# A normalised 3x3 convolution with low-rank factors: the factors' loads moved from SyncE's queue to ScalarE's, and ten idle TensorE products for eight

## The chip, the cores and the metric

The kernel runs on the 8 cores of one Trainium2 chip, one image of the batch to each core, with no traffic between cores. The metric is the device time of the slowest core in microseconds: 185.69 is the median of three runs before the change (185.56 to 186.05).

## The reference, cut to what matters

Each image is 256 channels of 80 x 80, in fp32.

```
W  = W0 + 2 * lora_B @ lora_A          # 256 x 256 x 3 x 3, rank 8 (the reference runs both convolutions)
n  = group_norm(x, 32 groups of 8 channels, eps 1e-5)
out = x + conv3x3(n, W, padding 1)
```

Before the convolution can start, the kernel needs the mean and variance of each group over the whole image, and the merged filter.

## The kernel before

Channels lie on the 128 partitions in two blocks (c = 0 and 1). The convolution is computed as a one-dimensional Winograd transform over rows: tiles of 4 output rows, 6 transform points, 3 taps along the columns. Image and filter are each split in a high and a low fp16 part, and TensorE multiplies high x high, low x high and high x low. The 6 points, in pairs and over two halves of the image, are six units; lines 1133 to 1205 run them one after the other on TensorE as 882 products (line 1121 issues every one).

What goes ahead of that is the head, about the first 29 us, and the change lies there:

- **SyncE** issues the loads on its own DMA queue in this order: the first 20 image rows of block 0 (`load_x(0, range(1))`, line 353; called x0 below), then, after a wait for `zeros_ready` (GpSimd's memset of the second factor's place, line 388), the three transfers of the low-rank factors (lines 355 to 358), then the other four pieces of block 0 (line 360; x1 to x4, 20, 20, 10 and 10 rows), the filter in four parts (line 362) and block 1 of the image (line 363).
- **TensorE** runs 16 products on zeros (line 1082, idle products), waits for all three factor transfers (line 1084), and computes ten factor products in fp32 with 16 rows (line 1103; two passes each), which are the low-rank term of the filter. After the first six of them (`SUMS_BEHIND`) two small products add the group sums of block 0 (line 1089). They need the statistics of the whole block. The last four factor products follow, then a product that adds squares of the filter and the factors (line 1108, for the fp16 scale), then eight idle products once three parts of the filter are merged (line 1113), then the convolution.
- **ScalarE** loads its table (line 585), takes statistics of x0 (lines 459, 464), sums of squares of the factors (line 469), statistics of x2, later sums of squares of the four filter parts (line 476), and scales and rounds the filter (line 606 on).
- **VectorE** takes statistics of x1, x3 and x4 (line 719), combines them (line 754), normalises, merges the factor products into the filter (line 693) and finds the filter's scale (lines 823 to 839).

The order on every engine is written out by hand, with semaphores between engines.

```
WARM_BANK, WARM_PRODUCTS, WARM_COLS = 6, 8, 256
...
            pe.wait_ge(lora_loaded, 3 * 16)
...
            pe.wait_ge(merged, 3)
            for _ in range(WARM_PRODUCTS):
                nc.tensor.matmul(ps[:, WARM_BANK, 0:WARM_COLS], warm[:, 0:P], warm[:, P:], start=True, stop=True)
```

Of the kernel before, what the change touches and what calls it, by code (L numbers as in the profile page):

```python
# [26 lines left out]
CH, H, W = 256, 80, 80  # L27
NC = CH // P
TAPS = 3
TAP_COLS = TAPS * CH  # L30
MERGES = (TAPS * TAPS + 1) // 2
LORA_PART = 8
LORA_B = TAPS * TAPS * CH
# [5 lines left out]
SUMS_BEHIND = 6  # L39
MERGE_ORDER = ((0, 0), (0, 1), (0, 3), (1, 3), (1, 4), (0, 4), (0, 2), (1, 0), (1, 1), (1, 2))  # L40

WARM_BANK, WARM_PRODUCTS, WARM_COLS = 6, 8, 256
EARLY_BANK, EARLY_PRODUCTS = 7, 16
W_PARTS = ((0, 6), (6, 9))
TILE_ROWS = 4
# [10 lines left out]
RANK = 8  # L56
# [36 lines left out]
QUARTERS = 4  # L93
# [33 lines left out]
def build(nc, x, w0t, lora_t, out):  # L127
# [3 lines left out]
    with ExitStack() as ctx:  # L131
# [3 lines left out]
        def sem(name):  # L135
            return ctx.enter_context(nc.semaphore(name))
# [51 lines left out]
        lora = prod[0:2 * RANK, 0].rearrange("p j n -> p (j n)")  # L188
# [8 lines left out]
        lora_loaded = sem("lora_loaded")  # L197
# [8 lines left out]
        zeros_ready = sem("zeros_ready")  # L206
# [129 lines left out]
        @block.sync  # L336
        def _(sp):
            def load_w(c):
                for part, (t0, t1) in enumerate(W_PARTS):
                    sp.dma_start(w_full[:, c, t0:t1, :], w0t[c * P:(c + 1) * P, t0:t1, :]  # L340
                                 ).then_inc(w_loaded[c][part], 16)

            def load_x(c, which=range(QUARTERS + 1)):


                for n, (half, slot_row, r0, r1) in enumerate(((0, 1, 0, 20), (0, 21, 20, 40), (1, 1, 40, 60),
                                                              (1, 21, 60, 70), (1, 31, 70, 80))):
                    if n not in which:
                        continue
                    sp.dma_start(xs[:, half, c, slot_row:slot_row + r1 - r0, :].rearrange("p h w -> p (h w)"),  # L350
                                 x_v[c, :, r0 * W:r1 * W]).then_inc(x_loaded[c][n], 16)

            load_x(0, range(1))
            sp.wait_ge(zeros_ready, 1)
            sp.dma_start(lora[0:RANK, 0:LORA_B + CH], lora_t.rearrange("r t n -> r (t n)")).then_inc(lora_loaded, 16)  # L355
            sp.dma_start(lora[RANK:2 * RANK, 0:LORA_PART * CH],  # L356
                         lora_t[:, 1:1 + LORA_PART, :].rearrange("r t n -> r (t n)")).then_inc(lora_loaded, 16)
            sp.dma_start(lora[RANK:2 * RANK, LORA_B + CH:LORA_B + 2 * CH], lora_t[:, TAPS * TAPS, :]
                         ).then_inc(lora_loaded, 16)
            load_x(0, range(1, QUARTERS + 1))  # L360
            for c in range(NC):
                load_w(c)
            load_x(1)

            def store(half, c):
                sp.dma_start(out_v[c, :, half * HALF_ROWS * W:(half + 1) * HALF_ROWS * W],
                             xs[:, half, c, 1:HALF_ROWS + 1, :].rearrange("p h w -> p (h w)")
                             ).then_inc(stored, 16)


            sp.wait_ge(y_done, Y_B0)
            for c in range(NC):
                store(0, c)

            sp.wait_ge(y_done, Y_LAST + 2 * TILE_ROWS)
            store(1, 0)

            last_out = out_v[1, :, HALF_ROWS * W:H * W].rearrange("p (t n) -> p t n", t=HALF_TILES)
            last_rows = xs[:, 1, 1, 1:HALF_ROWS + 1, :].rearrange("p (t r) w -> p t (r w)", r=TILE_ROWS)
            for g, (t0, t1, _) in enumerate(LAST_GROUPS):  # L380
                sp.wait_ge(y_done, Y_LAST + TILE_ROWS * (PRODS + 1 + g))
                sp.dma_start(last_out[:, t0:t1, :], last_rows[:, t0:t1, :]).then_inc(stored, 16)

            sp.wait_ge(stored, 16 * (NC + 1 + len(LAST_GROUPS)))
# [67 lines left out]
        def _(act):  # L452
# [61 lines left out]
            def scale_near(s, c):  # L514

                half, pair = UNITS[s]
                near, _, scalar = BASE_ROWS[pair]
                act.wait_ge(t_ready, done(s - 1, c))
                nc.scalar.activation(both_points(common[:, c]), two_rows(half, c, near, tiles_of(None)),  # L519
                                     ACT.Identity, scale=scalar).then_inc(near_scaled, 1)  # L520
# [60 lines left out]
                                         bias=bias[:, SHARE_OF[j], co:co + 1]).then_inc(prod_ready, 1)  # L581


            act.wait_ge(consts_ready, CONSTS)
            nc.scalar.activation(root_first[:], eps_tiny[:], ACT.Sqrt)
            act.wait_ge(tables_ready, len(MEAN_SHARES) + NJ + 2 * TILE_ROWS)
# [642 lines left out]
```

## Time and profile before

| | us |
|---|---|
| median of the three runs | 185.69 |
| the profiled execution, slowest core | 185.7 |
| its span, first to last instruction (core 5) | 183.5 |
| spans of the eight cores | 182.0 to 183.5 |
| TensorE busy in the span | 171.8 (94%) |
| VectorE busy | 155.1 (85%) |
| ScalarE busy | 95.5 (52%) |
| HBM read over the span | 9.07 MB |

2.2 us of the execution lie outside the span of its slowest core. A busy TensorE is not TensorE at its peak: its products overlap, and their ends are modelled. In a timeline a row gives start, time covered, engine, line, operation and count, and in brackets the idle time ahead of it with what ended it.

### The profile page before, as it was taken

What the parts mean: (1) busy time and instruction counts of PE and PEld (TensorE: products, weight loads), DVE (VectorE), ACT (ScalarE), POOL (GpSimd) and SP (SyncE); (2) the same over time, 40 slices, a digit from 0 to 9 for tenths busy, and PEclk for the clock granted to TensorE, in tenths of its full rate; (3) what the DMA queues carried; (4) which work ended last, traced back from release to release, by engine and by line L of the source; (5) the groups of instructions that cost most, each with busy time, mean ns of one, the idle gap of its engine ahead of it and who ended that gap; (6) DMA issues with size and microseconds to landing.
All of it is one profiled execution on the core that took longest, in us unless ns stands there. A gap on an engine that the chain in (4) does not pass through costs nothing.

```text
span 183.5 us, 2374 instructions; the slowest of 8 cores (182.0 to 183.5 us)
## 1 busy us (share of the span) xinstructions
PE 171.8 (94%) x932; PEld 96.9 (53%) x932; DVE 155.1 (85%) x200; ACT 95.5 (52%) x103; POOL 18.4 (10%) x54
## 2 busy tenths in 40 slices
PE   7199899999999999999999999999999999999980
PEld 4133444554555555555555555555555555555570
DVE  3045699999989999989999999998699993988982
ACT  3496898989869759926895196210821022000000
POOL 5000001100200500303060007000000000000000
PEclk9955555999999999999999999999999999999999
DMA  5999998000090394095479803990000098000826
GB/s 170 228 304 322 319 333 287 20 2 0 0 167 8 60 196 88 7 173 103 78 97 159 105 0 53 162 145 2 0 0 0 4 405 310 0 4 0 357 84 274
DMA packets 9514, 23.04 MB, mean 126 GB/s; under 512 B 520, under 2 KB 5648, under 8 KB 9104
## 3 DMA queue, kind: packets, MB, share of 16 engines
q0 software_dynamic: 6576, 7.28, 26.2%
q1 hardware_dynamic: 2928, 15.62, 25.2%
q8 instruction: 7, 0.11, 0.2%
q14 instruction: 3, 0.02, 0.0%
HBM read 9.07 MB, written 6.55 MB: 85 GB/s over the span
## 4 chain that ended last, share of the span: by engine, by line
PE 87%; DMA 4%; DVE 3%; ACT 2%; issue 1%; SPq 0%; POOL 0%; DVEq 0%; POOLq 0%
PE ps L1121 78%; PE ps L1103 9%; DMA prod<-lora_dram 4%; DVE xs L1074 2%; ACT prod L552 2%; PE ps L1089 1%; PE ps L1108 0%; POOL prod L388 0%; ACT w_hi L606 0%; SPq L355 0%; DVEq L131 0%; SPq L356 0%; DVE lora_bound L827 0%; DVE w_inverse L837 0%; DVE w_bound L831 0%
## 5 line engine op out<-in xcount | busy, mean ns | idle before, releaser
L1121 PE MATMUL ps<-u,w_hi 128*128 128x395 f16 (+3 forms) x588 | 104.4, 333 | 0.5 <-ACT w_hi L606 0.3
L1121 PEld LDWEIGHTS ps<-u,w_hi 128*128 128x128 f16 x588 | 57.4, 99 | 43.2 <-issue 1.5
L1121 PE MATMUL ps<-u,w_lo 128*128 128x395 f16 (+3 forms) x294 | 53.6, 329 | 0.0
L1121 PEld LDWEIGHTS ps<-u,w_lo 128*128 128x128 f16 x294 | 28.6, 98 | 20.2
L908 DVE SCALAR_TENSOR_TENSOR u<-t_rows,row_scale,u 128x1600 f16<-128x1600 f32 (+1 forms) x15 | 22.9, 1546 | 3.4 <-ACT u L534 2.5
L580 ACT ACTIVATE prod<-ps,bias,evac_scale 128x800 f32<-128x800 f32 x12 | 11.8, 1014 | 25.4 <-PE ps L1121 25.4
L534 ACT ACTIVATE u<-t_rows,row_scale 128x1600 f16<-128x1600 f32 (+1 forms) x13 | 18.4, 1421 | 3.6 <-DVE t_rows L887 1.8
L1103 PE MATMUL ps<-prod 16*128 16x512 f32 (+1 forms) x20 | 16.2, 994 | 4.0 <-DMA prod<-lora_dram 4.0
L719 DVE BATCH_NORM_STATS2 stats<-xs 128x6 f32<-128x400 f32 x16 | 8.1, 564 | 9.8 <-DMA xs<-x_dram 9.8
L869 DVE SCALAR_TENSOR_TENSOR common<-xs 128x1600 f32<-128x1600 f32 (+2 forms) x13 | 15.3, 1178 | 0.2 <-ACT xs L489 0.2
L1103 PEld LDWEIGHTS ps<-prod 16*128 16x128 f32 (+1 forms) x20 | 6.1, 325 | 12.2 <-issue 5.7
L489 ACT ACTIVATE xs<-xs,neg_mean 128x1600 f32<-128x1600 f32 (+4 forms) x7 | 10.7, 1542 | 3.2 <-DVE neg_mean L758 2.3
L578 ACT ACTIVATE prod<-ps,evac_scale 128x800 f32<-128x800 f32 x4 | 3.7, 922 | 14.4 <-PE ps L1121 14.4
L934 DVE SCALAR_TENSOR_TENSOR xs<-prod,xs 128x800 f32<-128x800 f32 x12 | 11.1, 983 | 0.0
L966 DVE TENSOR_TENSOR xs<-prod,xs 128x1600 f32<-128x1600 f32 x6 | 10.7, 1818 | 0.1
L1074 DVE SCALAR_TENSOR_TENSOR xs<-ps,evac_scale,xs 128x400 f32<-128x400 f32 (+2 forms) x20 | 9.4, 542 | 0.8 <-PE ps L1121 0.8
L1064 DVE SCALAR_TENSOR_TENSOR xs<-ps,evac_scale,xs 128x800 f32<-128x800 f32 x8 | 7.9, 1045 | 1.6 <-PE ps L1121 1.5
L442 POOL DMA_DIRECT2D common<-xs x4 | 6.8, 1832 | 21.5 <-ACT common L519 21.5
L894 DVE SCALAR_TENSOR_TENSOR t_rows<-common 128x800 f32<-128x800 f32 x8 | 7.9, 987 | 0.8 <-DMA common<-xs 0.7
L887 DVE SCALAR_TENSOR_TENSOR t_rows<-xs,common 128x400 f32<-128x400 f32 (+2 forms) x9 | 8.1, 897 | 0.3
L897 DVE SCALAR_TENSOR_TENSOR t_rows<-common 128x800 f32<-128x800 f32 x8 | 7.9, 982 | 0.0
L845 DVE SCALAR_TENSOR_TENSOR w_lo<-w_full,w_scale,w_hi 128x768 f16<-128x768 f32 x8 | 7.7, 1008 | 0.0
(102 smaller groups left out, 124.1 us busy)
## 6 DMA issues: line engine op xcount, KB each, us to landing
xs<-x_dram SPq DMA_DIRECT2D x6, 800.0 KB, 14.2
out_dram<-xs SPq DMA_DIRECT2D x3, 1600.0 KB, 6.0
common<-xs POOLq DMA_DIRECT2D x4, 800.0 KB, 10.3
xs<-x_dram SPq DMA_DIRECT2D x4, 400.0 KB, 17.3
prod<-spare POOLq DMA_DIRECT2D x4, 400.0 KB, 4.8
w_full<-w0t_dram SPq DMA_DIRECT2D x2, 768.0 KB, 15.1
prod<-spare POOLq DMA_DIRECT2D x2, 768.0 KB, 8.0
out_dram<-xs SPq DMA_DIRECT2D x1, 800.0 KB, 3.6
```

Source lines behind the costliest of these rows:

```text
L489: nc.scalar.activation(rows, rows, ACT.Identity, bias=neg_mean[:, c:c + 1]).then_inc(act_centred, 1)
L534: nc.scalar.activation(flat(u[:, s % 2, c, 0, tiles_of(g)]), flat(t_rows[:, c, tiles_of(g)]), ACT.Identity, scale=row_scale[:, c:c + 1]).t ...
L580: nc.scalar.activation(dst, src, ACT.Identity, scale=evac_scale[:, j:j + 1], bias=bias[:, SHARE_OF[j], co:co + 1]).then_inc(prod_ready, 1)
L719: nc.vector.bn_stats(stats[:, c, at:at + 2, :].rearrange("p n k -> p (n k)"), quarter(c, q)[:, piece * PIECE:(piece + 1) * PIECE]).then_in ...
L869: nc.vector.scalar_tensor_tensor(out=both_points(common[:, c, tiles], k), in0=two_rows(half, c, near, tiles, k), scalar=scalar, in1=two_ro ...
L887: nc.vector.scalar_tensor_tensor(out=both_points(t_rows[:, c, tiles], k), in0=two_rows(half, c, 0, tiles, k), scalar=A2 * B2, in1=both_poi ...
L908: nc.vector.scalar_tensor_tensor(out=flat(u[:, s % 2, c, 1, tiles_of(g)]), in0=flat(t_rows[:, c, tiles_of(g)]), scalar=row_scale[:, c:c + ...
L934: nc.vector.scalar_tensor_tensor(out=y, in0=plane(part[:, co, :]), scalar=scalar, in1=y, op0=ALU.mult, op1=ALU.add).then_inc(y_done, 1)
L966: nc.vector.tensor_tensor(y, part.rearrange("p c (t w) -> p c t w", w=W), y, ALU.add).then_inc(y_done, 1)
L1074: nc.vector.scalar_tensor_tensor(out=y, in0=src, scalar=evac_scale[:, at + row:at + row + 1], in1=y, op0=ALU.mult, op1=ALU.add).then_inc(y ...
L1103: nc.tensor.matmul(ps[:, DELTA_BANK[n], 0:cols], lora[0:rows, at:at + P], lora_bb[0:rows, 0:cols], start=True, stop=True).then_inc(delta_r ...
L1121: return nc.tensor.matmul(plane(ps[:, bank_of(k, co) + bank, 0:(t1 - t0) * W])[:, :, o0:o1], w[:, ci, UNITS[s][1][k], kw, co * P:(co + 1) ...
```

## The change

The three factor transfers go from SyncE's block to the head of ScalarE's, with the same wait ahead of them; SyncE issues x0 and x1 together and the rest behind, with no wait. The idle products ahead of the convolution are ten.

```
-WARM_BANK, WARM_PRODUCTS, WARM_COLS = 6, 8, 256
+WARM_BANK, WARM_PRODUCTS, WARM_COLS = 6, 10, 256
...
-            load_x(0, range(1))
-            sp.wait_ge(zeros_ready, 1)
-            sp.dma_start(lora[0:RANK, 0:LORA_B + CH], lora_t.rearrange("r t n -> r (t n)")).then_inc(lora_loaded, 16)
-            sp.dma_start(lora[RANK:2 * RANK, 0:LORA_PART * CH],
-                         lora_t[:, 1:1 + LORA_PART, :].rearrange("r t n -> r (t n)")).then_inc(lora_loaded, 16)
-            sp.dma_start(lora[RANK:2 * RANK, LORA_B + CH:LORA_B + 2 * CH], lora_t[:, TAPS * TAPS, :]
-                         ).then_inc(lora_loaded, 16)
-            load_x(0, range(1, QUARTERS + 1))
+            load_x(0, range(2))
+            load_x(0, range(2, QUARTERS + 1))
...
+            act.wait_ge(zeros_ready, 1)
+            act.dma_start(lora[0:RANK, 0:LORA_B + CH], lora_t.rearrange("r t n -> r (t n)")).then_inc(lora_loaded, 16)
+            act.dma_start(lora[RANK:2 * RANK, 0:LORA_PART * CH],
+                          lora_t[:, 1:1 + LORA_PART, :].rearrange("r t n -> r (t n)")).then_inc(lora_loaded, 16)
+            act.dma_start(lora[RANK:2 * RANK, LORA_B + CH:LORA_B + 2 * CH], lora_t[:, TAPS * TAPS, :]
+                          ).then_inc(lora_loaded, 16)
             act.wait_ge(consts_ready, CONSTS)
             nc.scalar.activation(root_first[:], eps_tiny[:], ACT.Sqrt)
```

## Rows read from the trace of the kernel before

**Rows 1.** The page's chain that ended last, core 5: shares of the span.

```profile
PE ps L1121 78%; PE ps L1103 9%; DMA prod<-lora_dram 4%; DVE xs L1074 2%; ACT prod L552 2%; PE ps L1089 1%; PE ps L1108 0%; POOL prod L388 0%; ACT w_hi L606 0%; SPq L355 0%; DVEq L131 0%; SPq L356 0%; DVE lora_bound L827 0%; DVE w_inverse L837 0%; DVE w_bound L831 0%
```

**Rows 2.** The chain in order of time, core 5: start, us, what.

```profile
2.12 6.52 DMA prod<-lora_dram
...
8.68 9.75 PE ps L1103 x12
18.43 0.53 PE ps L1089 x2
...
29.09 0.49 PE ps L1121
...
45.12 129.81 PE ps L1121 x765
```

**Rows 3.** Timeline of SyncE's queue, core 5: the first two groups of image loads.

```profile
0.75 0.38 SPq L350 DMA_DIRECT2D xs<-x_dram  x1
...
2.59 2.15 SPq L350 DMA_DIRECT2D xs<-x_dram  x4
```

**Rows 4.** Timeline of VectorE, core 5: statistics of block 0.

```profile
10.38 2.01 DVE L719 BATCH_NORM_STATS2 stats<-xs 128x6 f32<-128x400 f32 x4 [6.78 <-DMA xs<-x_dram]
...
16.44 1.05 DVE L719 BATCH_NORM_STATS2 stats<-xs 128x6 f32<-128x400 f32 x2 [0.87 <-DMA xs<-x_dram]
17.60 0.40 DVE L754 BATCH_NORM_AGGREGATE turn_in<-stats 128x2 f32<-128x54 f32 x1
```

**Rows 5.** Timeline of ScalarE, core 5: table, statistics of x0 and x2, filter squares.

```profile
0.74 1.28 ACT L585 ACT_TABLE_LOAD   x1 [0.74 <-PEq L1222]
...
7.25 1.54 ACT L459 ACTIVATE u<-xs 128x1600 bf16<-128x1600 f32 x1 [5.01 <-DMA xs<-x_dram]
...
13.48 1.54 ACT L459 ACTIVATE u<-xs 128x1600 bf16<-128x1600 f32 x1 [0.35 <-DMA xs<-x_dram]
...
23.62 1.47 ACT L476 ACTIVATE w_lo<-w_full 128x1536 bf16<-128x1536 f32 x1
```

**Rows 6.** Timelines of TensorE: first group sum on core 0, core 1, core 7.

```profile
17.62 0.56 PE L1089 MATMUL ps<-turn_in,group_ones 128*128 128x2 f32 x2 [0.64 <-DVE turn_in L754]
...
19.22 0.56 PE L1089 MATMUL ps<-turn_in,group_ones 128*128 128x2 f32 x2
...
19.07 0.58 PE L1089 MATMUL ps<-turn_in,group_ones 128*128 128x2 f32 x2
```

**Rows 7.** Timelines of VectorE: the combined statistics on core 1, core 2, core 7.

```profile
18.67 0.40 DVE L754 BATCH_NORM_AGGREGATE turn_in<-stats 128x2 f32<-128x54 f32 x1
...
17.86 0.40 DVE L754 BATCH_NORM_AGGREGATE turn_in<-stats 128x2 f32<-128x54 f32 x1 [0.21 <-ACT u L464]
...
17.77 0.40 DVE L754 BATCH_NORM_AGGREGATE turn_in<-stats 128x2 f32<-128x54 f32 x1
```

**Rows 8.** Cores: span in us and mean granted TensorE clock.

```profile
core 1: 183.3 us, clock 0.931
core 2: 183.2 us, clock 0.999
...
core 5: 183.5 us, clock 0.932
```

**Rows 9.** Windows, core 5: last three columns are granted clock, DMA share, GB/s.

```profile
4.50:7.00 2.50, 0.23 (x2) 0.00 (x0) 0.00 (x0) 0.00 (x0) 0.00 (x0) 1.00 0.93 174
7.00:9.50 2.50, 0.82 (x1) 0.50 (x2) 0.00 (x0) 2.22 (x3) 0.00 (x0) 0.80 1.02 283
```

**Rows 10.** Third filter part, core 5: its issue, and KB and us to landing.

```profile
6.59 0.69 SPq L340 DMA_DIRECT2D w_full<-w0t_dram  x1
...
w_full<-w0t_dram SPq DMA_DIRECT2D x1, 768.0 KB, 16.6
```

**Rows 11.** Core 5: the idle products, and the window where the clock rises.

```profile
26.97 1.87 PE L1113 MATMUL ps<-warm 128*128 128x256 f16 x8
...
32.00:33.00 1.00, 1.00 (x6) 0.52 (x5) 1.00 (x2) 1.00 (x1) 0.68 (x1) 0.80 0.22 90
```

## Prediction

> **What bounds the kernel now.** I read the chain of waits first. On core 5, the slowest, it is TensorE nearly throughout: 78% convolution, 9% factor products, 4% the landing of the factors [rows 1]. In order of time [rows 2] it runs so: the last factor transfer is issued at 2.12 and lands 6.52 later, the first six factor products take 9.75, the group sums begin at 18.43, the convolution at 29.09, and from 45.12 on TensorE runs 129.81 us with nothing between. A change in the head is therefore worth what it takes off the start of the convolution, and nothing behind 45 us gives it back or takes it.
>
> Then I asked what else stands close behind in the head, from the timelines. The reader is to see two paths that meet at the group sums. One is factors: landing, then 9.75 us of products. The other is image: x0 reaches ScalarE at 7.25 and x2 at 13.48 [rows 5], x4 reaches VectorE at 16.44, and the statistics are combined from 17.60 to 18.00 [rows 4]. Core 0 shows what follows when the factors are early: there the sum starts at 17.62, after 0.64 us of waiting for VectorE [rows 6]. On core 5 the sum starts at about 18.4, so the statistics (18.00) are ahead of it by little. Core 1 is the telling one: its statistics end at 18.67 + 0.40 = 19.07 [rows 7] and its sum starts at 19.22 [rows 6], 0.15 later; both paths arrive there nearly together. With that 0.15 the statistics of core 5 would let the sum start at 18.15, 0.3 before it does. Core 7 has the two far apart: 18.17 + 0.15 = 18.32 against 19.07 [rows 6, 7]. From the sum to the convolution is 29.09 - 18.43 = 10.66 on core 5 [rows 2], work that the change doesn't touch except for the idle products.
>
> **The change part by part.**
>
> *The factors' landing.* They leave a queue in which they stood behind x0. Earliest: their issue cannot begin before GpSimd's memset, which it waited for before, so the last is issued about when it was, 2.12, and lands no later for it; with x0 out of its way it could land well ahead of 7.25, when x0 reaches ScalarE [rows 5]. Latest: behind x0 and x1, which SyncE now issues back to back; x1 reaches VectorE at 10.38 [rows 4]. So the landing, now 8.64 (2.12 + 6.52), is bounded by less than 7.25 and 10.38. I take about 7.3, the row it is nearest to: only x0 is surely ahead of the factors. The products then end at 7.3 + 9.75 = 17.1, ahead of the statistics, and the factors leave the path on every core. What is late next is the statistics. Core 5 gains 18.43 - 18.15 = 0.3, core 7 up to 19.07 - 18.32 = 0.75, core 1 nothing.
>
> *Issue on ScalarE.* Three DMA issues go ahead of its first statistics. No row shows such an issue on ScalarE; SyncE's take 0.38 for the first image piece and 0.54 each for the next four [rows 3], and 0.69 for a filter part [rows 10]. By these bounds three cost 1.1 to 2.1. ScalarE waits 5.01 us for x0 up to 7.25 [rows 5], so this is hidden; without that wait it would delay the statistics of x0 by the same 1.1 to 2.1. If the table load of 1.28 [rows 5] comes ahead of them, the factors are issued about 0.8 later and land at about 8.1 by my value, still in time for the statistics of core 5 (8.1 + 9.75 = 17.9).
>
> *SyncE's queue.* x1 is issued right behind x0, at 0.75 + 0.38 = 1.13 instead of 2.59 [rows 3], so all image and filter issues stand up to 1.46 us earlier. Is that worth anything at the landing? x1 was issued at 2.59 and reached VectorE at 10.38, x4 at 16.44 [rows 4]: the transfers queue, and the queue is moved by the engines behind it, not by the issue. The DMA share is 0.93 and 1.02 in the windows from 4.50 to 9.50 [rows 9], so there is no hole in which an earlier issue would start a transfer earlier. Bounds: -1.46 (all of the issue) to +0.2 (the factors' bytes, now ahead of parts of x1, are the same bytes). I take 0.
>
> One thing in these windows could speak otherwise: while the factors move, 4.50 to 7.00, the core gets 174 GB/s, and 283 in the next 2.5 us, with the engines equally busy [rows 9]. Either these transfers are dear wherever they stand, or they are dear because they stand in the image's queue. By the first nothing is won, by the second 2.5 x (1 - 174/283) = 0.96 us.
>
> The Trainium skill, "DMA: Bandwidth & Descriptors", section "Issuing engines are not separate DMA queues", takes the first side: transfers started from several engines run on the same 16 DMA engines and interleave, and starting them from more than one saves the issuing time alone. By that rule the time is 185.5, by the other reading 184.7. The windows can't decide between them.
>
> *Ten idle products.* Eight take 1.87 from 26.97 to 28.84 [rows 11], about 0.23 each; two more end at 29.3. The first convolution product starts at 29.09, held by ScalarE's first rounded filter part, and it and the wait for the next part cover 0.49 [rows 2], so the two products push the first one by 0.2 but the second, from 29.58 on, hardly. Cost between 0 and 0.2; I take 0.05. In return a gap of 0.25 us ahead of the convolution is filled. The granted clock is at half (1.2 GHz) until the window of 32 to 33 us, where it rises to full (2.4 GHz) [rows 11], although TensorE had gone from the idle products at 26.97 to the convolution at 29.09 with that gap alone [rows 2, 11]. Whether a filled gap makes it rise sooner in some core I can't read from one execution; it can give a few tenths on a core that just missed it. I count both at nothing together.
>
> *Sum.* Factors off the path: -0.3 on core 5 (183.5 to 183.2 [rows 8]), nothing on core 1, which has its statistics when it had them: 183.3. The slowest core is then core 1, -0.2, and with the 2.2 us outside the span the execution takes 185.5. The profiled execution, 185.7, is the median of the runs, so it needs no shift.
>
> **The rivals.**
>
> *The image comes earlier too.* For it: the low rate while the factors move [rows 9], and issues 1.46 earlier. Against it: busy engines. Everything would be 0.96 earlier: 184.7. If only the image gains and the filter doesn't, the gain is cut: the third filter part lands at 6.59 + 16.6 = 23.2 [rows 10], and ScalarE begins its squares at 23.62 [rows 5], so that after 0.4 us the filter is the wait, 185.3.
>
> *The factors come behind x1 (slower).* SyncE is now ahead by the length of the factors' issue; if the engines serve what was issued first, x1's 800 KB go ahead of the factors. Place: TensorE's wait ahead of the first factor product. They land at 10.4, the products end at 20.1, and the convolution starts 20.1 - 18.4 = 1.7 later: 187.4. It decides from a landing of about 8.4 on core 5 (8.64 less the 0.3 above), and on core 1 from when they landed before. For it: x1 needs until 10.38. Against it: a queue of their own.
>
> *x0 comes later (slower).* If the factors share the engines with x0, x0 lands later by up to the time that the factors took behind it, 8.64 - 7.25 = 1.4. ScalarE then takes its statistics later: it has 0.35 of waiting for x2 to spare on core 5 [rows 5], and on core 2 VectorE already waited for ScalarE, 0.21 [rows 7]. With the same spare core 2 would be 1.0 later, 183.2 + 1.0 [rows 8], the execution 186.4; it decides from 0.5 on. At half the delay core 2 stays at 183.6, 185.8.
>
> That sharing is what the Trainium skill, "DMA: Bandwidth & Descriptors", section "Queues, rings and completion order", states: each DMA engine takes turns between the queues that have work for it. No row here has two queues at work in the head; by that rule the factors would be early and x0 late at once.
>
> *It does nothing.* The factors land when they did; TensorE starts as before: 185.7.
>
> **How the numbers follow.** A measurement of this kernel can tell about 0.3%, 0.56 us, from no change: faster is below 185.13, slower above 186.25. Forecast, factors off the path and statistics where they were: 0.42, 185.5. It does nothing: 0.10, 185.7. Image earlier: 0.25, of which 0.21 below 185.13. x0 later: 0.15, of which 0.06 above 186.25. Factors behind x1: 0.08, all above. Unexplained shifts of the clock's rise, some tenths per core, spread each by 0.2, which puts another 0.05 on the fast side and 0.03 on the slow one: faster 0.26, within 0.3% 0.57, slower 0.17. The range goes from 184.6, just under the full gain of the image, to 186.4, x0 late by all it can be; it leaves out the factors behind x1.
>
> **What would show it.** Right: no wait of TensorE for the factors as the last thing ahead of the group sums; instead idle time ahead of line 1089 that VectorE's line 754 ends, on most cores, as on core 0 now. Line 754 at 17.6 to 18.7 as before. SyncE issuing from 0.75 with no gap, ScalarE's three issues within its wait for x0. From the group sums to the convolution 10.7 as before. Wrong, fast side: x4 reaching VectorE earlier than 16 on core 5 and 17 on core 1, and more than 200 GB/s between 4.5 and 7. Wrong, slow side: the factors landing after 9, or line 754 ended by ScalarE's line 464 on several cores. If the idle products matter, the convolution starts more than 0.1 behind ScalarE's line 606, or the clock rises within 1 us of it on all cores.

## The result and the profile after

The changed kernel takes 187.91 us (median of four runs, 187.48 to 188.12) against 185.82 for the kernel before beside it: 1.011 times as long, 95% interval 1.0086 to 1.0134. The prediction, 185.5 in a range of 184.6 to 186.4, is wrong: the kernel became slower, by more than the range allowed. The profiled execution took 188.1 us, its spans go from 184.2 to 185.9.

The chain of waits after, on the slowest core (core 2), in order of time: start, us, what.

```profile
1.29 0.59 ACTq L579
...
1.91 0.28 ACTq L580
...
2.21 9.49 DMA prod<-lora_dram
...
11.75 9.75 PE ps L1103 x12
21.50 0.53 PE ps L1089 x2
...
32.33 0.33 PE ps L1121
...
47.99 129.81 PE ps L1121 x765
```

Set against [rows 2], the long piece at the end is the same to the hundredth (129.81), the factor products take 9.75 as before, and the landing of the factors has grown from 6.52 to 9.49. The loss is there. Over the eight cores the first factor product starts at 9.86 to 11.75 (mean 10.82) where it started at 7.24 to 9.44 (8.52): 2.3 later. The group sums start 2.1 later in the mean (20.50 for 18.37), the convolution 2.15 (31.22 for 29.07), and the time is 2.09 longer.

The timelines of TensorE after, for [rows 6]: the first factor product of core 0, then the first group sum of cores 0, 1 and 7.

```profile
9.95 9.75 PE L1103 MATMUL ps<-prod 16*128 16x512 f32 x12 [5.22 <-DMA prod<-lora_dram]
19.63 0.59 PE L1089 MATMUL ps<-turn_in,group_ones 128*128 128x2 f32 x2
...
20.99 0.58 PE L1089 MATMUL ps<-turn_in,group_ones 128*128 128x2 f32 x2
...
20.72 0.59 PE L1089 MATMUL ps<-turn_in,group_ones 128*128 128x2 f32 x2
```

Core 0 is the one to watch. Before, its sum waited 0.64 for the statistics; now no sum waits for them, and TensorE stands 5.22 us ahead of the first product instead. The statistics themselves are, in the mean, where they were: in the timelines of VectorE, L754 on cores 1, 2 and 7, for [rows 7].

```profile
18.83 0.40 DVE L754 BATCH_NORM_AGGREGATE turn_in<-stats 128x2 f32<-128x54 f32 x1
...
17.70 0.40 DVE L754 BATCH_NORM_AGGREGATE turn_in<-stats 128x2 f32<-128x54 f32 x1
...
17.65 0.40 DVE L754 BATCH_NORM_AGGREGATE turn_in<-stats 128x2 f32<-128x54 f32 x1
```

They move by 0.16, -0.16 and -0.12, on the other cores by -1.65 (core 4) to 1.02 (core 6); the mean over the cores is 17.67 for 17.65. On every core they are done 1.7 us or more before the sum starts. SyncE's queue on core 5 issues all five image pieces in one stretch, for [rows 3], and ScalarE the factors ahead of its table load, for [rows 5]; first SyncE's row, then ScalarE's in a fence of its own.

```profile
0.75 3.25 SPq L350 DMA_DIRECT2D xs<-x_dram  x5
```

```profile
1.29 0.55 ACTq L579 DMA_DIRECT2D prod<-lora_dram  x1
1.87 0.28 ACTq L580 DMA_DIRECT2D prod<-lora_dram  x1
2.18 1.04 ACTq L582 DMA_DIRECT2D prod<-lora_dram  x1
3.24 1.28 ACT L585 ACT_TABLE_LOAD   x1 [3.24 <-issue]
...
7.55 1.54 ACT L453 ACTIVATE u<-xs 128x1600 bf16<-128x1600 f32 x1 [2.81 <-DMA xs<-x_dram]
```

All three issues stand by 3.22, and ScalarE still waits 2.81 for x0. The factors were issued as early as before and landed 2.3 later. Why, the packets of the DMA queues show. Here are those of core 0 after in four windows, 1.3 to 4.8, 4.8 to 6.1, 6.1 to 8.1 and 8.1 to 10.2 us: queue (q1 is SyncE's, q10 ScalarE's), packets, MB, share of the 16 engines.

```profile
q1 hardware_dynamic: 158, 0.93, 91.8%
...
q1 hardware_dynamic: 40, 0.24, 94.7%
q10 hardware_dynamic: 13, 0.08, 18.5%
...
q1 hardware_dynamic: 61, 0.37, 73.1%
q10 hardware_dynamic: 22, 0.07, 16.2%
...
q1 hardware_dynamic: 102, 0.57, 99.7%
q10 hardware_dynamic: 13, 0.00, 0.8%
```

Nothing of the factors moves until 4.8 us, when 0.93 MB of image are through: x0 (0.82 MB) and a little of x1. Then they come thinly spread, with image beside them all the time: microsecond by microsecond from 4 to 10, q10 moves 4, 9, 7, 12, 13 and 3 packets. They are all there only when x1 is nearly all there too.

### The profile page after: what moved, and what is told of

The parts are those of the page before. It is cut to its first block, busy times and chain, and to the rows that moved or that the text cites. A ratio compares the mean times of both kernels' runs of the same rounds, so it can differ in the third digit from the quotient of the medians.

```text
span 185.9 us, 2378 instructions; the slowest of 8 cores (184.2 to 185.9 us)
## 1 busy us (share of the span) xinstructions
PE 171.7 (92%) x934; PEld 97.1 (52%) x934; DVE 155.2 (83%) x200; ACT 95.5 (51%) x103; POOL 17.4 (9%) x54
## 4 chain that ended last, share of the span: by engine, by line
PE 87%; DMA 5%; DVE 2%; ACT 2%; issue 1%; ACTq 0%; POOL 0%; DVEq 0%; POOLq 0%
PE ps L1121 76%; PE ps L1103 9%; DMA prod<-lora_dram 5%; DVE xs L1074 2%; ACT prod L546 2%; PE ps L1113 1%; PE ps L1089 1%; ACTq L579 0%; POOL prod L382 0%; PE ps L1108 0%; DVEq L131 0%; ACTq L580 0%; DVE dev_in L765 0%; DVE neg_mean L758 0%; DVE deviation L763 0%
## 5 line engine op out<-in xcount | busy, mean ns | idle before, releaser
L483 ACT ACTIVATE xs<-xs,neg_mean 128x1600 f32<-128x1600 f32 (+4 forms) x7 | 10.7, 1542 | 5.7 <-DVE neg_mean L758 4.6
```

Source lines behind the costliest of these rows:

```text
L483: nc.scalar.activation(rows, rows, ACT.Identity, bias=neg_mean[:, c:c + 1]).then_inc(act_centred, 1)
```

## The experiments

Three explanations stood at the start. **Turns:** the DMA engines alternate between the two queues, and each small transfer waits for a share of the image. **A slow queue:** a transfer issued by ScalarE is slow whatever else runs. **Not the move:** the idle products push the convolution.

### The move alone, and the idle products alone

Edits: the kernel after with eight idle products; then the kernel before with ten.

```
-WARM_BANK, WARM_PRODUCTS, WARM_COLS = 6, 10, 256
+WARM_BANK, WARM_PRODUCTS, WARM_COLS = 6, 8, 256
...
-WARM_BANK, WARM_PRODUCTS, WARM_COLS = 6, 8, 256
+WARM_BANK, WARM_PRODUCTS, WARM_COLS = 6, 10, 256
```

> The move alone, with eight idle products. My theory, turns: the DMA engines take turns between SyncE's and ScalarE's queue, so that the three factor transfers each wait for a share of the image; the whole loss is in the landing. Then the factors land as in the changed kernel (first factor product at 9.9 to 11.8 us on the eight cores) and the time is 187.6 to 188.0. Rival, idle products: the two added ones cost the 0.4 to 0.5 us that they take; then 187.4 or less.

> The ten idle products alone, on the kernel before. Turns: 185.7 to 186.0, no change that can be told, as the second convolution product waits for ScalarE anyway. Rival, idle products: 186.2 to 186.4, as the convolution starts 0.2 later and the rest runs behind it.

The move alone: 188.31 against 186.21, ratio 1.0099 (1.0069 to 1.013), first factor product at 10.37 to 11.69. Ten idle products alone: 185.84, ratio 0.9979 (0.9964 to 0.9993). All of the loss is the move's. The idle products cost nothing that shows: from the sum to the convolution it is 10.7 us, with eight or ten.

### Six transfers in place of three

```
+            for t0, t1 in ((0, 5), (5, 10)):
+                act.dma_start(lora[0:RANK, t0 * CH:t1 * CH], lora_t[:, t0:t1, :].rearrange("r t n -> r (t n)")
+                              ).then_inc(lora_loaded, 16)
...
-            act.wait_ge(lora_loaded, 3 * 16)
+            act.wait_ge(lora_loaded, 6 * 16)
```

The other two transfers are halved in the same way; eight idle products.

> The move with eight idle products, and each of ScalarE's three transfers cut in two by columns: the same bytes in six transfers. Turns: three more turns of 1.5 to 2 us each, factors 4 to 6 us later than in the changed kernel (first factor product at 14 to 17 us), time 191 to 194. Rival, shared rate (the factors are late because their bytes get only a share of the engines): the same bytes land as in the changed kernel, 9.9 to 11.8, time 187.6 to 188.3, and a little more for three more issues.

190.81, ratio 1.0241 (1.0204 to 1.0277). The first factor product starts at 12.02 to 13.99, mean 13.02, against 10.91 with three: 2.1 us for three more transfers of the same bytes. The packets of core 0 in the windows 4.6 to 6.6, 6.6 to 8.6, 8.6 to 10.6 and 10.6 to 12.6 us:

```profile
q10 hardware_dynamic: 19, 0.05, 10.7%
...
q10 hardware_dynamic: 18, 0.05, 12.9%
...
q10 hardware_dynamic: 39, 0.05, 9.6%
...
q10 hardware_dynamic: 20, 0.00, 1.0%
```

0.05 MB come per 2 us, then nearly empty packets. So the bytes don't set this: the same bytes in six transfers come 2.1 later. But 0.7 us for each was well under the 1.5 to 2 that were expected, and how much one turn holds these runs don't settle. The sixth transfer is also issued later, at 3.5 to 4.8, than the third of three, at 2.2, and may owe a part to that; on core 0, though, all six issues stand by 3.95, before the first packet of any moves.

### x1 held back until the factors are there

The move with eight idle products; SyncE holds x1 and all that follows it.

```
-            load_x(0, range(2))
-            load_x(0, range(2, QUARTERS + 1))
+            load_x(0, range(1))
+            sp.wait_ge(lora_loaded, 3 * 16)
+            load_x(0, range(1, QUARTERS + 1))
```

> The move with eight idle products, and SyncE holds x1 and all behind it until the factors have landed: ScalarE's queue then shares the engines with x0 alone. Turns: the factors land right behind x0, first factor product at 7 to 9 us as before the change; the image comes later by the hole in SyncE's queue, 1.5 to 3 us, so the sums wait for VectorE and the time is 186.5 to 188.5. Rival, slow queue (ScalarE's queue starts late or moves slowly by itself): first factor product at 9.9 or later though nothing but x0 is in the way.

With nothing behind x0, the same three issues on ScalarE's queue land in time: first factor product at 7.31 to 8.85. On core 3 all moves in one stretch, 4.6 to 6.6 us:

```profile
q10 hardware_dynamic: 47, 0.15, 30.0%
q1 hardware_dynamic: 14, 0.04, 5.5%
```

So the queue isn't slow; it is x1, with what follows it, on the other queue that makes the factors late. The time was 190.95, ratio 1.0248 (1.0204 to 1.0292), far more than expected: the hole in the image brought the statistics to 22.5 to 23.1 on four cores, and 18.0 to 19.8 on the others.

### One packed transfer, on either queue, at three moments

The factors lie packed in memory as 16 rows with their zeros, so that one transfer brings them and no memset goes ahead; the waits count 16 in place of 48, and there are eight idle products. On ScalarE at once, then the two variants on SyncE, behind x0 and ahead of it:

```
-            nc.gpsimd.memset(lora_bb, 0.0).then_inc(zeros_ready, 1)
...
-            act.wait_ge(zeros_ready, 1)
...
+            act.dma_start(lora[0:2 * RANK, 0:LORA_B + 2 * CH], lora_t.rearrange("r t n -> r (t n)")
+                         ).then_inc(lora_loaded, 16)
...
+            load_x(0, range(1))
+            sp.dma_start(lora[0:2 * RANK, 0:LORA_B + 2 * CH], lora_t.rearrange("r t n -> r (t n)")
+                         ).then_inc(lora_loaded, 16)
+            load_x(0, range(1, QUARTERS + 1))
...
+            sp.dma_start(lora[0:2 * RANK, 0:LORA_B + 2 * CH], lora_t.rearrange("r t n -> r (t n)")
+                         ).then_inc(lora_loaded, 16)
+            load_x(0)
```

> One transfer in place of three: the 16 rows of factors are laid out whole in DRAM, zeros included, so that one transfer of 16 rows on 16 engines brings them, with no memset ahead of it; ScalarE issues it at once, SyncE's queue as in the changed kernel, eight idle products. Turns: one turn only, so the factors land at the end of x0's share or earlier, first factor product at 5.5 to 8 us, the sums wait for the statistics, 185.0 to 185.9. Rival, shared rate of two queues: the factors share the engines with x0 and x1 by bytes and land at 9 or later, 187 or more.

> The same single transfer, issued by SyncE behind x0 as in the kernel before, eight idle products. Turns: in one queue no turns are taken, so that it lands right behind x0, first factor product at 6.5 to 8.5 us, and 11 KB on each engine in place of 19 KB on eight of them; 185.0 to 185.9. Rival, three transfers are no dearer than one: as the kernel before, first factor product at 7.2 to 9.4, ratio 1.000 within 0.002.

> The same single transfer, issued by SyncE ahead of x0, eight idle products. Turns: first in the one queue, first factor product at 3.5 to 5 us, x0 later by 0.5; the sums wait for the statistics of the image on every core, with 2 to 4 us of idle time ahead of line 1089, and the time says what the statistics alone allow: 185.0 to 186.0. Rival, the factors are the bound however early they come: 1 us or more faster than e6.

Then the one on ScalarE with `act.wait_ge(consts_ready, 1)` ahead of its issue, and the first and third once more:

> The single packed transfer on ScalarE's queue as in e5, but issued only after a memset of GpSimd, at 1.3 us, when the changed kernel issues its first one: SyncE has then issued x0 and starts on x1. Turns: one turn, taken at the end of x0's share, so the first factor product starts with x0's landing or a little before, at 5.5 to 8.5 us, and later than in e5 (5.0 to 6.3); the time is 185.2 to 186.2. Rival, late issue (what cost the 2 us is that ScalarE issues after x1): first factor product at 9 or later, 187 or more.

> The kernel of e5 once more, for its time. First factor product at 5.0 to 6.3 us, the sums wait for the statistics on every core: 185.0 to 185.9 where the kernel before takes 185.8, ratio 0.995 to 1.000.

> The kernel of e7 once more, for its time. First factor product at 4.3 to 4.7 us; with the factors 1 us earlier still than in e9 nothing more is won if the statistics bound the start: the same time as e9 within 0.3. If the factors' bytes ahead of x0 delay the image, 0.3 to 0.5 slower than e9.

These six, the two runs after them and the first run of the last version were on chips whose mean granted clock was 0.81 to 0.95 on many cores, for the kernel before too, so landings are compared here and times only where a ratio stands. First factor product: on ScalarE at once 4.99 to 6.25, and 5.66 to 7.20 the second time; behind `consts_ready` 6.13 to 7.97; on SyncE behind x0 8.11 to 9.77; ahead of x0 4.29 to 4.66, both times. Behind x0 in SyncE's queue one transfer was expected to come earlier than three; its mean is 8.79, theirs 8.52, so there the number made no difference. In all of them but the one behind x0 the sum waits for VectorE's L754 on every core, and starts at 17.0 to 19.0. Ahead of x0 the ratio was 0.9946 (0.9912 to 0.998).

The run behind `consts_ready` was meant to tell turns from a late issue. It doesn't: its issue stands at 0.87, against 0.74 at once and 1.29 in the kernel after. Two more runs were needed.

### One transfer late, three transfers early

Edits: the packed transfer behind the memset of the kernel after, which is kept; and the packed factors in three transfers with no memset.

```
+            nc.gpsimd.memset(lora_bb, 0.0).then_inc(zeros_ready, 1)
...
+            act.wait_ge(zeros_ready, 1)
             act.dma_start(lora[0:2 * RANK, 0:LORA_B + 2 * CH], lora_t.rearrange("r t n -> r (t n)")
```

```
+            act.dma_start(lora[0:RANK, 0:LORA_B + 2 * CH], lora_t[0:RANK].rearrange("r t n -> r (t n)")
+                          ).then_inc(lora_loaded, 16)
+            act.dma_start(lora[RANK:2 * RANK, 0:LORA_B + CH],
+                          lora_t[RANK:2 * RANK, 0:TAPS * TAPS + 1, :].rearrange("r t n -> r (t n)")).then_inc(lora_loaded, 16)
+            act.dma_start(lora[RANK:2 * RANK, LORA_B + CH:LORA_B + 2 * CH], lora_t[RANK:2 * RANK, TAPS * TAPS + 1, :]
+                          ).then_inc(lora_loaded, 16)
```

> The kernel after with the three factor transfers in one (16 rows, the zeros in it), issued on ScalarE at the same moment as the first of the three, behind the same memset, which is kept; eight idle products. In the eighth experiment the issue stood at 0.87, not at 1.29, so the moment of the issue and the number of transfers are not yet apart. The theory (each transfer waits its turn behind a share of the image, whenever it is issued): one turn, behind x0's share, first factor product at 6.1 to 8.0, statistics last ahead of the sums, ratio to the kernel before 0.995 to 1.000. The rival (what is issued behind the first image piece on the other queue comes late, be it one or three): first factor product at 9.5 to 11.7, ratio 1.006 to 1.013.

> The packed factors in three transfers again (8 rows and 11 taps, 8 rows and 10 taps, 8 rows and 1 tap), issued on ScalarE at once, at 0.74, with no memset ahead; eight idle products. The theory (a turn for each transfer): the first moves at once, the second and third wait a turn each, first factor product at 8.0 to 10.5, one turn less than the 9.9 to 11.8 of the kernel after; ratio 0.998 to 1.010. The rival (the moment of the issue decides): first factor product at 5.0 to 7.2 as with one transfer issued at 0.74, ratio 0.994 to 1.000.

One transfer issued at 1.29: first factor product at 8.91 to 10.28, mean 9.73, ratio 1.0067 (1.0014 to 1.012). Here the theory fell: one transfer alone is late when issued then, and the rival had most of it. Three transfers issued from 0.74 on: 8.57 to 9.89, mean 9.12, ratio 1.0021 (0.9966 to 1.0077), in the range of the turns and not in that of the rival. But the second and third of them were issued at 1.34 and 1.65. On all eight cores the 16 packets of the first are through by 4.2 us, none follow until 5, and the other two transfers come behind that, as the one issued at 1.29 does. So the moment of each issue explains this run as well, and the two runs don't part it from the number of transfers. The packets of the one late transfer show how it waits; core 3, windows 4.6 to 6.6 and 6.6 to 8.6 us:

```profile
q10 hardware_dynamic: 18, 0.18, 46.0%
...
q10 hardware_dynamic: 14, 0.00, 0.9%
```

The bytes of all 16 rows are through in the first window; 14 packets without countable bytes follow in the second, and only then TensorE starts, at 9.14. The execution holds 32 packets for these 16 rows, and 96 for the 48 rows of the six transfers: as many nearly empty ones as rows. (The image and the filter have 16 for 128 rows: in the first 60 us of core 0, 2016 packets for 14 loads.) I read them as the signals of the landing; the profile doesn't name them. Core 3 is the clearest case; on core 0 the bytes themselves come between 6 and 9 us, and TensorE starts at 10.03. Beside it the transfer issued at once, core 0, 1.3 to 4.8 us, where TensorE starts at 5.30:

```profile
q10 hardware_dynamic: 32, 0.18, 18.4%
```

All 32 are through before x0 is. I read the two together so: a transfer issued on the second queue once x0 is under way waits for image ahead of its bytes, and again ahead of its empty packets. The means of the first factor product:

| | first factor product, mean |
|---|---|
| three transfers behind x0 on SyncE (before) | 8.52 |
| one behind x0 on SyncE | 8.79 |
| one on ScalarE, issued at 0.74 (two runs) | 5.68, 6.42 |
| one on ScalarE, issued at 0.87 | 6.97 |
| one on ScalarE, issued at 1.29 | 9.73 |
| three on ScalarE, from 0.74 | 9.12 |
| three on ScalarE, from 1.29 (after; the move alone) | 10.82, 10.91 |
| six on ScalarE, from 1.29 | 13.02 |

Of the 2.3 us from before to after, one transfer on the second queue, issued when the first of three was, already costs 1.2 (9.73 - 8.52), and three on it another 1.1 (10.82 - 9.73). This split is rough. The packed transfer brings 176 KB in 16 rows, the three bring 152 KB in 24; the last of the three is issued 0.9 later; and the rows are of several chips, where one kernel gave 5.68 and 6.42. How much of the 1.1 is the number, the later issue or the layout is not shown.

### A version that beats both

The packed transfer on SyncE ahead of x0, ten idle products, and eight factor products ahead of the group sums; run twice.

```
-SUMS_BEHIND = 6
+SUMS_BEHIND = 8
```

> e10 with ten idle products and eight factor products ahead of the group sums in place of six (SUMS_BEHIND 8): the factors come early enough that two more fit ahead of the statistics. My theory: the path behind the sums is then VectorE's merges and ScalarE's squares, so the convolution starts 10.3 to 10.5 after the first group sum instead of 10.7, and the eight products end by 17.6, ahead of most statistics: ratio 0.993 to 0.999 to the kernel before, the fastest of all. Rival, the sums come later for the two products (17.6 to 18 on every core): no gain over e10.

> The kernel of the eleventh experiment once more, for its time beside the kernel before at a granted clock near 1. The theory (the factors in one transfer ahead of the image, on SyncE's queue, leave the image as the last arrival): first factor product at 4.2 to 4.8 us, sums behind the statistics at 17.2 to 18.5 on every core, against 17.6 to 19.2 before, so 0.3 to 1.0 us less on the slowest core: ratio 0.994 to 0.999. The rival (the cores' spread of the image's landing takes the gain on the slowest core): ratio 0.999 to 1.003 with sums of the slowest core at 19.0 or later.

The first run gave 0.9935 (0.9901 to 0.997), the second, at a granted clock like that of [rows 8], 185.29 against 185.88: 0.9961 (0.9943 to 0.998). The convolution starts at 28.47 to 29.29, before at 28.27 to 29.91; the slowest core gains 0.6, as the time does. `SUMS_BEHIND` gave nothing: from the sum to the convolution it stays 10.7. TensorE of core 0 and of core 1 in the second run, first factor products and first sum:

```profile
4.65 9.80 PE L1097 MATMUL ps<-prod 16*128 16x512 f32 x16
18.55 0.56 PE L1083 MATMUL ps<-turn_in,group_ones 128*128 128x2 f32 x2 [4.09 <-DVE turn_in L748]
...
4.65 13.16 PE L1097 MATMUL ps<-prod 16*128 16x512 f32 x16
17.75 0.59 PE L1083 MATMUL ps<-turn_in,group_ones 128*128 128x2 f32 x2
```

On core 0 the statistics end last (L748 is the old L754), on core 1 the eight products do, by about half a microsecond; its statistics had been combined from 16.74 on.

## Why the prediction was wrong, step by step

- **The factors' landing** is the step that failed: the path on which they would come, and so the term "about 7.3" of the sum. It was bounded by "less than 7.25 and 10.38" and taken as about 7.3, because "only x0 is surely ahead of the factors". TensorE had them at 9.86 to 11.75, past the upper end on six cores. The queue of before had been the protection: in one queue, what stands behind x0 comes ahead of x1. On a queue of its own, each step of each transfer met x1. "They leave a queue in which they stood behind x0" took what was removed for a wait and didn't count that the same order had kept x1 behind the factors.
- **The upper bound** carried the right size: by x1's landing, "the factors come behind x1" gave 187.4, and the time was 187.91. The landing kept near x1: 9.95 and 10.18 on core 0, 11.32 and 11.82 on core 1 (first factor product, VectorE's start on x1), between 1.24 ahead of it (core 6) and 0.39 behind (core 2). That the number came near is in part luck, as its mechanism was another: the factors' packets begin ahead of x1's end, at about 5 us, and are strung out along it. It had a chance of 0.08, and the range left it out; "a queue of their own", which was put against it, was what caused it.
- **The rule of turns.** The rows of q1 and q10 show both queues at work in the same windows, as the Trainium skill, "DMA: Bandwidth & Descriptors", section "Queues, rings and completion order", has it: an engine takes turns between the queues with work. The trace agrees from 4.8 us on. In the window ahead of that, 1.3 to 4.8, q1 moved alone although the factors were issued, and 0.93 MB of image went first. What the prediction drew from the rule, factors early and x0 late at once, came out the other way: ScalarE reaches x0 at 6.89 in the mean (7.01 before), and the factors are late. In these runs the queue with few bytes paid for the turns, not the one with many.
- **Issue on ScalarE**, "1.1 to 2.1", took 1.4 to 2.1 with the gaps between, hidden as said: 2.81 us of waiting remain in ScalarE's row.
- **SyncE's earlier queue** was worth 0, as said: x1 is issued right behind x0, and the combined statistics stand at 17.67 in the mean for 17.65. By the Trainium skill, "DMA: Bandwidth & Descriptors", section "Issuing engines are not separate DMA queues", starting transfers from more than one engine saves the issuing alone; for the image these rows agree. For the factors the other queue was no saving but a loss: issued as early, they came 2.3 later. The windows of core 5, for [rows 9], show the rest:

```profile
4.50:7.00 2.50, 0.22 (x2) 0.00 (x0) 0.00 (x0) 0.23 (x2) 0.00 (x0) 1.00 0.98 239
7.00:9.50 2.50, 0.00 (x0) 0.00 (x0) 0.00 (x0) 1.92 (x3) 0.00 (x0) 1.00 0.98 250
```

The 174 GB/s of before became 239, the 283 became 250: the low rate was spread, not removed. As the image's statistics came no earlier in the mean, the reading in which the factors were dear for standing in the image's queue, and the 0.96 with it, falls.
- **Ten idle products** at nothing: right, by the run with them alone. On core 5 they take 2.29 for 1.87 [rows 11] and lie in the wait for the filter. The filled gap gave nothing that shows either: the convolution starts 2.15 later in the mean, and the spans are 2.09 longer.
- **From the sum to the convolution** 10.66: right, 10.7 on each core. So the statistics, which the forecast had made the last wait, now wait for TensorE instead, as the first group sum's consumer shows in the view of waits of core 2 (engine, what it waited for, us, times, longest):

```profile
DVE neg_mean L758 <- PE ps L1089: 4.0, 1, 4.0
```

- Of the signs named for the wrong side, "the factors landing after 9" came on all eight cores. Half of a sign for the fast side came too, the 239 GB/s between 4.5 and 7 on core 5, but x4 was not earlier (VectorE reaches it at 17.18 there and 17.67 on core 1): a higher rate in a window was no gain in time. And what the forecast said of factors off the path was right as a condition: brought there early in one transfer, they leave the sum to the statistics on most cores, and the last version gains 0.4%.

## What to carry to other kernels

Here a small, urgent transfer was ordered by its queue: ahead of the first large piece or right behind it, in the same queue, it kept that place, and on a second queue, issued later than that piece, it shared the engines with all that the first queue had in front. Before moving one to another engine, list what will stand beside it on the DMA engines until it lands, not what stood ahead of it. If it must have its own queue, issue it no later than the first large one, and try it as one transfer: issued at 0.74 it was in time here, at 1.29 it was not.

## What had not been expected of the hardware

- How steep the moment of issue is: 0.13 us later (0.74 to 0.87) brought the one transfer 0.6 to 1.3 later, and 0.55 us (0.74 to 1.29) 3.3 to 4.1 later, the first image piece being issued at 0.75 each time. The same kernel differed by 0.7 between its two runs, so only the second step is clear of that.
- That a landing can wait after its bytes: on core 3 of the one late transfer, packets without bytes, as many as the factors' rows, came in good part behind image and behind all the bytes.
- The hole of the experiment that held x1 back brought the statistics of four cores 4 to 6 us later than in the kernel after, and of the other four 0.3 to 2.6. On the four late ones SyncE issued x1 at 8.4 to 8.8, on the others at 7.3 to 7.8, and its fourth issue from there took 1.8 to 1.9 us for about 0.7. That is about 2 us; where the rest comes from isn't settled.
- The same products have two paces. Twelve passes took 9.75 where TensorE had waited for the factors in the kernels before and after, and 6.70 on core 0 with the transfer ahead of x0 (second run), where they follow the idle products at once. Following at once isn't enough: on cores 6 and 7 of that run it was 9.75 all the same, and in the last version core 0 takes 9.80 and core 1 13.16 for the same 16 passes. What decides isn't shown. On core 0 of the run with 6.70 the granted clock is recorded at 0.94 from 4.4 to 8 us and at 0.50 (1.2 GHz) from 8 on. In the kernel after it is recorded as 1.00 (2.4 GHz) on core 0 while the slow pace runs, so early in an execution the pace of a known instruction said more than that column.
